# A quantized attention kernel: squares kept in PSUM, one score tensor, powers of two on GpSimd and two more roundings on VectorE

## The edit

`sq` is gone: ScalarE squares in place in PSUM, in one of two remainder tensors `rem[t]`, and the exponential reads it there. There is one score tensor, so that the scores of tile 1 wait for the rounding of tile 0, and their place in TensorE's order is now the end of the step. GpSimd makes the powers of both tiles and the halvings of tile 0; its loads are put between. VectorE keeps the halvings of tile 1 and rounds 10 tiles of 16, ScalarE 6.

```diff
--- before.py
+++ after.py
@@ -838,14 +838,13 @@
             lev = [sb6(f"lev{k}", [P, 2, N], F16) for k in range(2)]
             halv = [sb6(f"halv{k}", [P, 2, N], F16) for k in range(2)]
             pw2 = [sb6(f"pw2{k}", [P, 2, N], I16) for k in range(2)]
-            sq = [sb6(f"sq{k}", [P, N], F32) for k in range(2)]
             ex = [sb6(f"ex{k}", [P, 2, N], F32) for k in range(2)]
             esum = [sb6(f"esum{k}", [P, 2, 2], F32) for k in range(2)]
             rat = [sb6(f"rat{k}", [P, 2, N], U16) for k in range(2)]
             rmu = [sb6(f"rmu{k}", [P, 2, N], BF16) for k in range(2)]
             trb = [sb6(f"trb{k}", [P, 2 * TPB, P], BF16) for k in range(2)]
-            scp = [ps6(f"scp{k}", [P, N]) for k in range(2)]
-            rem = ps6("rem", [P, N])
+            scp = ps6("scp", [P, N])
+            rem = [ps6(f"rem{k}", [P, N]) for k in range(2)]
             avp = [ps6(f"avp{k}", [P, TPB, HD]) for k in range(2)]
             s_ld = [sem6(f"s2_loaded{k}") for k in range(2)]
             s_vl = [sem6(f"s2_v_loaded{k}") for k in range(2)]
@@ -854,6 +853,7 @@
             s_a = sem6("s2_levels_rounded")
             s_ad = sem6("s2_levels_rounded_by_vector")
             s_lev = sem6("s2_levels")
+            s_hp = sem6("s2_halvings_by_gpsimd")
             s_hv = sem6("s2_halvings")
             s_p = sem6("s2_powers")
             s_rm = sem6("s2_remainders")
@@ -897,7 +897,7 @@
 
 
             LVL, HLV, POW, REM, EXP_, LOG, RATIO, BITS, TRN, WGT, SUM, COPY = 1, 1, 1, 2, 2, 3, 3, 4, 4, 5, 6, 7
-            ON_VECTOR = [2 * n + 1 for n in range(GRP)]
+            ON_VECTOR = sorted([2 * n + 1 for n in range(GRP)] + [4, 12])
             NV = len(ON_VECTOR)
 
             def wait_rounded(eng, i, n, lag, t):
@@ -945,34 +945,77 @@
                     def put_v(u, bh):
                         g.dma_start(vst[u][:, :, :].rearrange("p a d -> p (a d)"),
                                     v_scr[ds(bh, 1), :, :].rearrange("a p x -> p (a x)")).then_inc(s_vl[u], 16)
+
+                    def power(i, n, t, on):
+                        m = (n - POW) % 2
+                        g.wait_ge(s_hp, pair(i, n, HLV) + 1)
+                        g.wait_ge(s_hv, pair(i, n, POW) + 1)
+                        if t and on(0):
+
+                            wait_rounded(g, i, n, 0, 1)
+
+                        wait_from(g, s_e, tile(i, n, POW, t) - 3)
+                        g.sem_inc(s_seen, 1)
+                        g.tensor_scalar(pw2[m][:, t, :], halv[m][:, t, :], -128.0, 128.0 * (127 + 1024), ALU.mult,
+                                        ALU.add).then_inc(s_p, 1)
+
+                    def halving(i, n):
+                        m = (n - HLV) % 2
+                        g.wait_ge(s_lev, pair(i, n, HLV) + 1)
+
+                        wait_from(g, s_rm, tile(i, n, HLV, 0) - 3)
+                        g.sem_inc(s_seen, 1)
+                        g.tensor_scalar(halv[m][:, 0, :], lev[m][:, 0, :], s(MINV), s(MOFF), ALU.mult, ALU.add
+                                        ).then_inc(s_hp, 1)
+
+                    def step(i, n, on, first, last):
+                        if on(POW):
+                            halving(i, n)
+                            power(i, n, 0, on)
+                            power(i, n, 1, on)
+                        if n == 1 and not first:
+                            g.wait_ge(s_sc, i * (2 * GRP))
+                            put_qk(1, i * 2 + 1)
+                            g.wait_ge(s_lev, i * GRP)
+                            put_bias(1, i * 2 + 1)
+                        if n == 2 and not first:
+                            g.wait_ge(s_av, i * GRP - HP)
+                            put_v(0, i * 2)
+                        if n == 5 and not last:
+                            g.wait_ge(s_sc, i * (2 * GRP) + TPB)
+                            put_qk(0, i * 2 + 2)
+                            g.wait_ge(s_lev, i * GRP + HP)
+                            put_bias(0, i * 2 + 2)
+                        if n == 6 and not first:
+                            g.wait_ge(s_av, i * GRP)
+                            put_v(1, i * 2 + 1)
                     for u in range(2):
                         put_qk(u, u)
                         put_bias(u, u)
                         put_v(u, u)
-                    with g.Fori(1, BH // 2) as i:
-                        for u in range(2):
-
-                            g.wait_ge(s_sc, i * (2 * GRP) + (u - 1) * TPB)
-                            put_qk(u, i * 2 + u)
-
-                            g.wait_ge(s_lev, i * GRP + (u - 1) * HP)
-                            put_bias(u, i * 2 + u)
-
-                            g.wait_ge(s_av, i * GRP + (u - 1) * HP)
-                            put_v(u, i * 2 + u)
+                    for n in range(GRP):
+                        step(0, n, lambda lag, n=n: n >= lag, True, False)
+                    with g.Fori(1, ITER - 1) as i:
+                        for n in range(GRP):
+                            step(i, n, lambda lag: True, False, False)
+                    for n in range(GRP):
+                        step(ITER - 1, n, lambda lag: True, False, True)
+                    step(ITER, 0, lambda lag: lag > 0, True, True)
 
                 @block.tensor
                 def _(pe):
                     def remainder(i, n, t):
                         m = (n - REM) % GRP
                         if t == 0:
+                            pe.wait_ge(s_hp, pair(i, n, REM) + 1)
+                        else:
                             pe.wait_ge(s_hv, pair(i, n, REM) + 1)
 
-                        wait_from(pe, s_sq, tile(i, n, REM, t))
+                        wait_from(pe, s_e, tile(i, n, REM, t) - 1)
                         for c in range(2):
                             cs = slice(c * 512, (c + 1) * 512)
-                            pe.matmul(rem[:, cs], ident16[:, :], lev[m % 2][:, t, cs], start=True, stop=False)
-                            ins = pe.matmul(rem[:, cs], mident[:, :], halv[m % 2][:, t, cs], start=False, stop=True)
+                            pe.matmul(rem[t][:, cs], ident16[:, :], lev[m % 2][:, t, cs], start=True, stop=False)
+                            ins = pe.matmul(rem[t][:, cs], mident[:, :], halv[m % 2][:, t, cs], start=False, stop=True)
                         ins.then_inc(s_rm, 1)
 
                     def scores(i, n, t):
@@ -980,9 +1023,12 @@
                         if q == 0:
                             pe.wait_ge(s_ld[u], i * 16 + 16)
 
-                        wait_rounded(pe, i, n, 1, t)
+                        if t:
+                            wait_rounded(pe, i, n, 0, 0)
+                        else:
+                            wait_rounded(pe, i, n, 1, 1)
                         for c in range(2):
-                            ins = pe.matmul(scp[t][:, c * 512:(c + 1) * 512], stage[u][:, 0, q * P:(q + 1) * P],
+                            ins = pe.matmul(scp[:, c * 512:(c + 1) * 512], stage[u][:, 0, q * P:(q + 1) * P],
                                             stage[u][:, 1, c * 512:(c + 1) * 512], start=True, stop=True)
                         ins.then_inc(s_sc, 1)
 
@@ -1005,30 +1051,28 @@
                             remainder(i, n, 0)
                         if on(0):
                             scores(i, n, 0)
-                            scores(i, n, 1)
                         if on(REM):
                             remainder(i, n, 1)
                         if on(SUM):
                             weighted(i, n)
+                        if on(0):
+                            scores(i, n, 1)
                     pipelined(step, pe, SUM)
 
                 @block.scalar
                 def _(act):
                     def square(i, n, t):
                         act.wait_ge(s_rm, tile(i, n, REM, t) + 1)
-
-                        wait_from(act, s_e, tile(i, n, REM, t) - 1)
-
-                        act.activation(sq[t][:, :], rem[:, :], ACT.Square, scale=-1.0, bias=s(SQB)).then_inc(s_sq, 1)
+                        act.activation(rem[t][:, :], rem[t][:, :], ACT.Square, scale=-1.0, bias=s(SQB)).then_inc(s_sq, 1)
 
                     def rounded(i, n, t):
                         u, q = divmod(2 * n + t, TPB)
-                        if q < 2:
+                        if q < 3:
                             act.wait_ge(s_nb, i * 2 + u + 1)
                         act.wait_ge(s_sc, tile(i, n, 0, t) + 1)
 
                         wait_from(act, s_lev, pair(i, n, 0) - 1)
-                        act.activation(a16[n % 2][:, t, :], scp[t][:, :], ACT.Identity, scale=s(C_ATT),
+                        act.activation(a16[n % 2][:, t, :], scp[:, :], ACT.Identity, scale=s(C_ATT),
                                        bias=nbst[u][:, q:q + 1]).then_inc(s_a, 1)
 
                     def step(i, n, on):
@@ -1040,13 +1084,12 @@
```

(26 more changed lines are left out.)

## The program it belongs to

```python
def _int_exp(x_int, sf):
    x0_int = jnp.floor(-0.6931 / sf)
    x_int = jnp.maximum(x_int, 30.0 * x0_int)
    qf = jnp.floor(x_int / x0_int)            # the halvings
    r = x_int - x0_int * qf                   # the remainder
    exp_int, exp_sf = _int_polynomial(r, sf)  # a square and a constant
    exp_int = jnp.maximum(jnp.floor(exp_int * 2.0 ** (n - qf)), 0.0)

attn = jnp.einsum('bhnd,bhmd->bhnm', q, k) * attn_scale
attn, a_scale = fq_act(attn)                  # rounded to 256 levels
exp_int, _ = _int_exp(x_int, sf)
ratio = exp_sum / jnp.maximum(exp_int, 1.0)
...                                           # to the nearest power of two, at most 15
out = jnp.einsum('bhnm,bhmd->bhnd', attn, v)
```

## Where the time went without the edit

| | us |
|---|---|
| median of the runs | 5246.68 |
| lowest, highest | 5245.25, 5248.32 |
| profiled execution, its own time | 5249.61 |
| span of the profiled execution | 5248.0 |
| TensorE busy (79%) | 4142.0 |
| VectorE busy (86%) | 4499.4 |
| ScalarE busy (67%) | 3516.5 |
| GpSimd busy (15%) | 793.9 |

### Profiler output for the unedited kernel

One profiled execution on the slowest core, in us unless ns is written; L12 is line 12 of the kernel. 1 busy time (PEld: TensorE's weight loads), 2 busy tenths in 40 slices (PEclk: granted clock), 3 DMA queues, 4 the chain that ended last, 5 costly groups with the idle time before them and its releaser, 6 DMA issues. The chain is left out here.

```text
span 5248.0 us, 71905 instructions
## 1 busy us (share of the span) xinstructions
PE 4142.0 (79%) x17358; PEld 1690.6 (32%) x17359; DVE 4499.4 (86%) x8828; ACT 3516.5 (67%) x3611; POOL 793.9 (15%) x853
## 2 busy tenths in 40 slices
PE   3376778787688888888888888888888725899999
PEld 1122111111122222222222222222222225776678
DVE  6853999999999999999999999999999985435555
ACT  2155444444399999999999999999999932111111
POOL 5000222222100000000000000000000020630045
PEclk9975555555555555555555555555555555899999
DMA  3012000000023333333333333333333306212233
GB/s 56 6 29 46 7 7 7 7 7 7 6 66 77 75 79 75 76 80 75 77 78 76 79 76 76 79 76 76 79 76 76 81 10 182 83 61 77 77 98 99
DMA packets 914557, 324.98 MB, mean 62 GB/s; under 512 B 829109, under 2 KB 900959, under 8 KB 914207
## 3 DMA queue, kind: packets, MB, share of 16 engines
q1 hardware_dynamic: 893000, 283.40, 22.7%
q0 software_dynamic: 21504, 40.93, 2.9%
HBM read 61.52 MB, written 61.36 MB: 23 GB/s over the span
## 5 line engine op out<-in xcount | busy, mean ns | idle before, releaser
L974 PE MATMUL rem<-lev,ident 128*128 128x512 f16 x1536 | 952.2, 620 | 443.3 <-ACT sq L1022 442.6
L1078 DVE SCALAR_TENSOR_TENSOR ex<-sq,sc,pw 128x1024 f32<-128x1024 f32 x768 | 982.4, 1279 | 40.8 <-ACT sq L1022 21.2
L975 PE MATMUL rem<-halv,mident 128*128 128x512 f16 x1536 | 973.4, 634 | 0.0
L1040 ACT ACTIVATE ex<-ex,esum 128x1024 f32<-128x1024 f32 x768 | 876.8, 1142 | 0.0
L1022 ACT ACTIVATE sq<-rem,sc 128x1024 f32<-128x1024 f32 x768 | 847.6, 1104 | 8.1 <-PE rem L975 8.1
L1054 ACT ACTIVATE rat<-ex 128x2048 uint16<-128x2048 f32 x384 | 733.7, 1911 | 19.6
L985 PE MATMUL scp<-st 16*128 16x512 f16 x1536 | 723.1, 622 | 26.8 <-DMA st<-qk_scr 26.3
L713 ACT ACTIVATE dab<-sdf 128x1024 f32<-128x1024 f32 x384 | 393.2, 1024 | 510.8 <-PE sdf L691 510.8
L739 DVE CUSTOM_DVE_ANT_0 sums<-sps,dab 128x512 f32<-128x512 f32 x768 | 515.7, 732 | 19.4 <-ACT dab L713 19.4
L974 PEld LDWEIGHTS rem<-lev,ident 128*128 128x128 f16 x1536 | 195.6, 127 | 1039.3 <-ACT sq L1022 767.9
L1068 DVE TENSOR_SCALAR a<-scp,sc,nbst 128x1024 int16<-128x1024 f32 x384 | 513.5, 1337 | 5.6 <-PE scp L985 5.6
(11 more groups left out here) (276 smaller groups left out, 5650.5 us busy)
## 6 DMA issues: line engine op xcount, KB each, us to landing
xs_scr<-zero SPq DMA_DIRECT2D x17, 768.0 KB, 6.7
xr<-xs_scr SPq DMA_DIRECT2D x136, 96.0 KB, 1.9
ys_scr<-yo SPq DMA_DIRECT2D x136, 96.0 KB, 1.6
qk_scr<-qk SPq DMA_DIRECT2D x128, 48.0 KB, 1.7
st<-qk_scr SPq DMA_DIRECT2D x96, 64.0 KB, 2.0
st<-qk_scr POOLq DMA_DIRECT2D x96, 64.0 KB, 2.3
trb<-rmu SPq DMA_TRANSPOSE x384, 3.7
x_scr<-xT SPq DMA_DIRECT2D x16, 384.0 KB, 3.5
```

The source lines that it names most:

```text
L974: pe.matmul(rem[:, cs], ident16[:, :], lev[m % 2][:, t, cs], start=True, stop=False)
L975: ins = pe.matmul(rem[:, cs], mident[:, :], halv[m % 2][:, t, cs], start=False, stop=True)
L1040: act.activation(ex[m][:, t, :], ex[m][:, t, :], ACT.Ln, scale=esum[m][:, 1, t:t + 1]).then_inc(s_ln, 1)
L1078: v.scalar_tensor_tensor(out=ex[m][:, t, :], in0=sq[t][:, :], scalar=s(KAPPA), in1=pw2[m][:, t, :].bitcast(BF16), op0=ALU.add, op1=ALU.mul ...
```

## On the chip

| | before | after |
|---|---|---|
| median, us | 5246.45 | 5168.44 |
| span of the profiled execution, us | 5248.0 | 5167.0 |
| ScalarE busy in 3000 to 3600 us | 595.76 | 593.78 |
| VectorE busy in 3000 to 3600 us | 592.67 | 573.48 |
| one step (28 matmul records), us | 7.14 | 6.90 |

A forecast was written before the change was run, and what follows sets the result against it. VectorE and ScalarE were taken to bound the attention stage together; ScalarE's bound allowed 115 us less, of which 0.17 us a pair over 384 pairs, 67 us, was taken, giving 5180 us, range 5120 to 5320.

The forecast's parts named there:

- VectorE and ScalarE bound the step together, TensorE and GpSimd do not: Attention stage: ScalarE busy 595.76 of 600 us, VectorE 592.67, both binding; TensorE at 504.12 not, GpSimd nearly free.
- VectorE's terms: Per pair: powers -0.69 us, halvings about -0.4, rounding +0.33, two PSUM exponentials +0.06 each; net -0.65 busy, -0.45 period.
- ScalarE's bound of 0.30 us a step, 115 us in all: ScalarE loses a quarter of a 1.19 us rounding per pair: bound 6.84 us, 115 us less over 384 pairs.
- Not all of that comes: Attention pairs: six steps of eight keep ScalarE's work, engines run apart under a step; so 0.17 us a pair, 67 us.
- GpSimd fits beside VectorE: Three GpSimd instructions a pair, about 1.0 us each, beside VectorE instructions reading PSUM; 3 us and copies fit into 7.
- the rival of 2.3 us each: Two-operation GpSimd instructions run like two-input ones: pair 7.5 us, 140 us more, 5385 us; slower was given 0.22.

## Afterwards

### Why the prediction came out right, and which of its steps did not

The kernel became 78 us faster, from 5246.45 to 5168.44 us, where 67 us to 5180 us had been forecast. **The main cause is the quarter of a rounding a step that ScalarE no longer makes.** A step is the work on one pair of score tiles, and there are 384. ScalarE set the step of the attention stage (busy 595.76 us of 600), and each step became 0.24 us shorter, 7.14 to 6.90 us. With these roundings given back to ScalarE and everything else of the change kept, the kernel took 5253.5 us, no faster than before (5247.8), at a step of 7.13 us.

- **"VectorE and ScalarE bound the step together, TensorE and GpSimd do not": right but for one shade.** ScalarE alone set the step, since relieving VectorE alone gained nothing (the run just told); VectorE stood 7 us of 600 behind it. Moving the two roundings alone, in the kernel before, gave 5308.0 us, since VectorE then became the limit (busy 600.00 of 600). So VectorE's relief is worth nothing by itself and is what makes the other gain possible. TensorE and GpSimd did not bind: with two more of every 16 roundings moved from ScalarE to VectorE, and the same work on those two, the step fell further, to 6.84 us.
- **VectorE's terms: the net was near, its parts were off, and that they cancelled was luck.** An exponential reading PSUM was put at 0.06 us more, twice a step, and cost nothing (1274 ns against 1279). Half of the halvings was put at 0.4 us less and gave 0.23, because 1024 elements take 576 ns where 2048 took 808. One bit operation became longer, 687 to 737 ns, which the sum did not have. The powers left with their 0.69 us and the rounding kept its 1.34. VectorE's busy time a step, in which overlaps count once, went from 592.67 / 84.04 = 7.05 to 573.48 / 86.93 = 6.60 us: 0.45 less, and 0.45 of period had been forecast.
- **ScalarE's bound of 0.30 us a step, 115 us in all: too high.** Its instructions overlap at their ends, so a rounding of 1.20 us is worth about 1.1 us of period: a step without one takes 6.02 us against 7.12. A quarter of 1.10 is 0.275, 106 us over 384 steps.
- **"Not all of that comes", 0.17 us a step: mis-sized, the step was 0.24.** The reason given was that ScalarE has the old work in six steps of eight and that the engines can run apart by less than a step. Those steps did keep their length, but almost the whole gain of the others stayed: of the 1.10 us won in one step of four, only 0.14 was lost again, in the step behind it (7.26 instead of 7.12 us), where ScalarE's second square waits for TensorE's remainder.
- **The fill of the pipeline was missing from the sum: 8.4 us more.** GpSimd's first tensor_scalar of the stage starts 7.4 us after its input is ready, and the remainder, ScalarE's square and all behind them wait for it. A small GpSimd tensor_scalar issued earlier took most of that delay instead, and the stage from first to last score matmul fell from 2651.7 to 2646.0 us; 2.8 us of longer fill were left. The two misses partly cancel, which is luck too: 0.24 us a step are 92 us over the stage, 25 more than the 67 forecast, and the first square came 10.4 us later (8.4 of fill by the third pair, the rest a later start and small differences), which leaves about the 81 us that lie between the two profiled executions.
- **GpSimd fits beside VectorE: right, and for the reason given.** About 1.0 us was forecast for each of its instructions and 1.05 and 1.19 measured, so the rival of 2.3 us each, which would have made 5385 us, did not come. Their place beside VectorE instructions that read PSUM is what the change stands on: with the squares put back into SBUF, so that the exponential has two SBUF inputs, the kernel took 5557.6 us, 389 more than the changed one, with GpSimd's halvings going from 1195 to 1779 ns and VectorE's from 576 to 1205. The prediction named that placing but gave the PSUM squares no price of their own.

### What to carry to other kernels

Here two engines were nearly full: relieving the one that stood just behind gave nothing, and loading it from the other gave a loss. Only both together paid, and the balance is worth trying in small units (8, 10 and 12 of 16 roundings on VectorE gave 5253.5, 5168.4 and 5141.6 us with the same code around them). Before giving work to GpSimd, look at what VectorE runs in the same microsecond: here an operand in PSUM instead of SBUF was worth 389 us. Price a moved instruction by the distance between starts, not by its duration, and do not price half an instruction at half its time: half of an 808 ns halving took 576.

### What the runs showed of the hardware

- A GpSimd instruction and a VectorE exponential with both tensor inputs in SBUF hardly ran together: the GpSimd halving that was issued 0.36 us into the exponential took 1.97 us instead of 1.19. The delay passed to the next VectorE instruction, 1.42 us instead of 0.55. The exponential's own mean did not show it (1284 against 1274 ns).
- The first tensor_scalar on GpSimd in the attention stage started 7.1 us after a MODIFY_POOL_CONFIG of GpSimd's sequencer, with an idle time that the profile gives to issue. It was paid by whichever tensor_scalar came first, even one of 64 columns that took 0.39 us.
- ScalarE's square written in place in PSUM took 1077 ns, and 1110 ns when written to SBUF with the rest of the program the same. That did not shorten the step: with ScalarE's roundings as before, the step was 7.13 us against 7.14.
